# Token scores in row tiles of 64, rows moved inside the chip, and a new order of a pair's end

## The diff under test

Token scores: K and Q are drained without masks, three heads of 40 rows in a column. TensorE multiplies one head at a time, over 40 rows, in two row tiles that begin at partitions 0 and 64, one for each scores bank. Heads whose rows do not begin there are brought there by eight transfers per pair from SBUF to SBUF (`q_moved`, `k_moved`, `k_tail_moved`) on SyncE's queue. The heads' order becomes `HEAD_ORDER`, and V's columns and Wout's rows follow it.

The end of a pair: QT01 goes behind the next pair's first channel scores, with `turn_stack` between V0 and V1; GpSimd picks the extra tokens (`pick_ca`), ScalarE copies unit 3's turned probabilities (`copy_turned`), and `softmax3_end` goes to the end of VectorE's body. In `project(at, 0)` the hidden product precedes `add_probs3`. The diff, cut to its core:

```diff
+HALF = 64
+TAIL_ROWS = HID - QC
+HEAD_ORDER = [0, 3, 6, 2, 1, 4, 7, 5]
...
-        k_blocks = sb("k_blocks", [KC, 2, 3, 2, KEYS])
-        k_last = sb("k_last", [KL, 2, 2, 2, KEYS])
+        q_moved = sb("q_moved", [HALF + D, 2, 4, 2 * S])
+        k_rows = sb("k_rows", [KC, 2, 2, KEYS])
+        k_tail = sb("k_tail", [TAIL_ROWS, 2, 2, KEYS])
+        k_moved = sb("k_moved", [HALF + D, 3, 2, KEYS])
+        k_tail_moved = sb("k_tail_moved", [HALF + D, 2, 2, KEYS])
         v_sb = sb("v_sb", [S, 2, 2, HID])
         m = sb("m", [S, 2 * HT])
...
+            def move_k_tail(filled, par):
+                sp.wait_ge(d_drained, filled)
+                sp.dma_start(k_tail_moved[HALF:HALF + D, par], k_tail[D:2 * D, par]) \
+                    .then_inc(k_tail_in_place, 16)
+
+            def move_k(filled):
+                sp.wait_ge(d_drained, filled)
+                sp.dma_start(k_moved[HALF:HALF + D, 0:2], k_rows[D:2 * D]).then_inc(k_in_place, 16)
+                sp.dma_start(k_moved[0:D, 0], k_rows[2 * D:KC, 0]).then_inc(k_in_place, 16)
+                sp.dma_start(k_moved[HALF:HALF + D, 2], k_rows[2 * D:KC, 1]).then_inc(k_in_place, 16)
+
+            def move_q_tail(filled, par):
+                sp.wait_ge(a_drained, filled)
+                sp.dma_start(q_moved[HALF:HALF + D, par, 2], qT[D:2 * D, par, 2]) \
+                    .then_inc(q_in_place, 16)
+
+            def move_q(filled, par):
+                sp.wait_ge(a_drained, filled)
+                sp.dma_start(q_moved[HALF:HALF + D, par, 0:2], qT[D:2 * D, par, 0:2]) \
+                    .then_inc(q_in_place, 16)
+                sp.dma_start(q_moved[0:D, par, 0], qT[2 * D:KC, par, 0]).then_inc(q_in_place, 16)
+                sp.dma_start(q_moved[HALF:HALF + D, par, 3], qT[2 * D:KC, par, 1]) \
+                    .then_inc(q_in_place, 16)
+
+            move_q_tail(RING_A.no("prologue", "QM")[0] + 1, 0)
+            move_q(RING_A.no("prologue", "QT01")[0] + 1, 0)
+            move_k_tail(RING_D.no("prologue", "KT2")[0] + 1, 0)
+            move_k(RING_D.no("prologue", "KT01")[0] + 1)
...
                 if not first:
-                    for b in range(2):
-                        sp.wait_ge(d_drained, out_made[b])
-                        store(b, before[b])
+                    sp.wait_ge(d_drained, out_made[0])
+                    store(0, before[0])
+                if more:
+                    move_k_tail(tail_out, par)
+                if not first:
+                    sp.wait_ge(d_drained, out_made[1])
+                    store(1, before[1])
                     if more:
-                        load_x(row, 1 - at.par)
+                        load_x(row, par)
                 if more and ahead:
                     sp.wait_ge(x_split, x_done)
                     load_xT(pair)
                     sp.wait_ge(ctx_split, ctx_done)
                     load_ctx(pair)
+                if more:
+                    move_q_tail(q_tail_out, par)
+                    move_k(keys_out)
+                if more and ahead:
                     sp.wait_ge(a_filled, xg_made)
                     load_xh(pair)
+                if more:
+                    move_q(q_out, par)
...
+            def pick_ca(at):
+
+                pool.wait_ge(scored, at.lin(8, 4))
+                pool.wait_ge(ctx_split, at.lin(CTX_SPLIT, 2 * CTX_SPLIT))
+                if at.kind != "first":
+                    pool.wait_ge(hs_twice, at.lin(2))
+                if at.kind != "first":
+                    pool.wait_ge(d_drained, RING_D.no(At(0, 0, 0, "first"), "CA1")[0] + 1)
+                for j in range(4):
+                    rows = slice(32 * j, 32 * j + 32)
+                    gp.tensor_copy(ca_now[rows, :, j, :],
+                                   ca_rows[rows, bass.ds(at.lin(2, 2), 2), :]).then_inc(picked, 1)
+                    pool.wait_ge(picked, at.lin(4, j + 1))
+
...
                 if at.kind != "last":
+                    pick_ca(at)
                     stack_m(at)
                 pool.wait_ge(d_drained, RING_D.no(at, "PV2")[0] + 1)
...
+            def copy_turned(n):
+
+                for half in range(2):
+                    act.wait_ge(turned_full, n * 2 + (half + 1))
+                    copy(probsT[0:KEYS, 4 * half:4 * half + 4, :],
+                         turned[half][0:KEYS, :].rearrange("k (h q) -> k h q", h=4)) \
+                        .then_inc(turned_out, 1)
+
             def body(at):
                 more, first = at.kind != "last", at.kind == "first"
...
                 if not first:
                     values_before(at, 0)
                     values_before(at, 1)
+                exps_turned(unit(at, 0))
                 if more:
                     high_ctx(at)
-                exps_turned(unit(at, 0))
                 if not first:
                     high_hidden(at, 0)
-                    copy_probs3(at)
                 copy_tiles(at, 0)
                 if not first:
                     high_hidden(at, 1)
+                    copy_probs3(at)
                 exps_turned(unit(at, 1))
                 exps(unit(at, 2), 0, KEYS)
...
                     front(at, "XG")
                     exps3(at)
                 exps(unit(at, 3), 1, KEYS)
+                copy_turned(unit(at, 3))
                 if not more:
                     exps3(at)
                 if more:
...
                 par = 0 if at == "prologue" else 1 - at.par
                 src = piece(at, name)
                 if name == "KT01":
-                    for j in range(3):
-                        for c in range(2):
-                            ins = v.tensor_scalar(
-                                k_blocks[:, c, j],
-                                src[0:KC, c * 2 * KEYS:(c + 1) * 2 * KEYS]
-                                    .rearrange("p (b k) -> p b k", b=2),
-                                hmask[:, 0, j, 0:1], None, ALU.mult)
+                    ins = copy(k_rows[:].rearrange("p c b k -> p (c b k)"), src[0:KC, 0:4 * KEYS])
                 elif name == "KT2":
-                    for j in range(2):
-                        ins = v.tensor_scalar(
-                            k_last[:, par, j],
-                            src[0:KL, 0:2 * KEYS].rearrange("p (b k) -> p b k", b=2),
-                            hmask[0:KL, 0, j, 0:1], None, ALU.mult)
+                    ins = copy(k_tail[:, par].rearrange("p b k -> p (b k)"),
+                               src[0:TAIL_ROWS, 0:2 * KEYS])
                 else:
                     ins = copy(m_rows[:, :, :, :],
                                src[:, 0:2 * S].bitcast(BF16)
...
                 if first:
                     late(at, 2)
                 if more:
-                    softmax3_end(at)
-                    pick_ca(at.lin(2, 2))
                     front(at, "MsT")
                 norm(at, 2)
-                turned_copy(unit(at, 3), KEYS)
                 if more:
                     maxima(unit(at, 4), S)
                     split_max(at.next(), 0)
...
                 else:
                     last_hidden(0)
                 norm(at, 3)
-                if not more:
-                    softmax3_end(at)
+                softmax3_end(at)
...
                     if name == "KT2":
                         pe.wait_ge(ctx_split, split(CTX_SPLIT))
                     for i, k in enumerate((0, 1) if name == "KT01" else (2,)):
-                        rows = KL if k == 2 else KC
+                        rows = TAIL_ROWS if k == 2 else KC
                         last = passes(dst[0:rows, i * 2 * KEYS:(i + 1) * 2 * KEYS], C_PASSES,
...
             def token_scores(at, b):
                 tok = slice(b * S, (b + 1) * S)
-                for half, runs in enumerate((((0, 0, 3), (1, 0, 1)), ((1, 1, 2), (2, 0, 2)))):
-                    col = 0
-                    for c, j, heads in runs:
-                        width, rows = heads * KEYS, KL if c == 2 else KC
-                        keys = k_last[:, at.par] if c == 2 else k_blocks[:, c]
-                        last = mm(scores[half][:, col:col + width], qT[0:rows, at.par, c, tok],
-                                  keys[:, j:j + heads, b, :],
-                                  start=True, stop=True)
-                        col += width
-                    last.then_inc(scored, 1)
+                low, high = slice(0, D), slice(HALF, HALF + D)
+                q_low = [qT[low, at.par, c, tok] for c in range(3)] + [q_moved[low, at.par, 0, tok]]
+                k_low = [k_rows[low, 0, b], k_rows[low, 1, b], k_tail[low, at.par, b],
+                         k_moved[low, 0, b]]
+                q_high = [q_moved[high, at.par, c, tok] for c in range(4)]
+                k_high = [k_moved[high, 0, b], k_moved[high, 1, b], k_tail_moved[high, at.par, b],
+                          k_moved[high, 2, b]]
+                for k in range(4):
+                    for half, qs, ks in ((0, q_low, k_low), (1, q_high, k_high)):
```

(69 more changed lines are left out.)

## The computation

```python
enc, ca = ctx[:, :124], ctx[:, 124:]
hs = mha(x @ Wq, enc @ Wk, enc @ Wv)            # 128 x 124 scores per head
ca_q1 = einsum('btc,th->bch', ca, Wq_ca)[:, indices]    # indices: 128 of 192
ca_hs1 = mha(ca_q1, x, x)                       # 128 x 128 scores per head
ca_hs2 = mha(ca_hs1 @ Wq, ca @ Wk_ca, ca @ Wv_ca)       # 128 x 4 scores per head
out = (hs + ca_hs2) @ Wout + b_out + x
```

## Baseline

| | us |
|---|---|
| median of 3 runs (266.4 to 270.07) | 267.62 |
| the profiled execution's own time | 265.44 |
| its span in the profile | 263.6 |
| PE busy in the span | 222.4 (84%) |
| DVE busy | 197.3 (75%) |
| ACT busy | 116.9 (44%) |
| POOL busy | 53.8 (20%) |

### One profiled run, no edit

The page is one execution under the profiler, slowest core; times in us unless marked ns, Lnnn a source line. Parts: engine busy times, 40 slices in busy tenths (PEclk is TensorE's granted clock), DMA queues, the critical chain, the costliest instruction groups (busy, mean ns, idle before and its releaser), DMA issues.

```text
span 263.6 us, 5751 instructions
## 1 busy us (share of the span) xinstructions
PE 222.4 (84%) x1788; PEld 195.8 (74%) x1802; DVE 197.3 (75%) x548; ACT 116.9 (44%) x422; POOL 53.8 (20%) x138
## 2 busy tenths in 40 slices
PE   0279689999379998999799979997999799989784
PEld 0269566989278986799588968896879677976683
DVE  2875957888554987699686988698869785988583
ACT  3235626162406454627342754374447345525551
POOL 3330170205000350033202340134003500300000
PEclk9999968999959997999799999999999889999999
DMA  7993221029902500152005100510051003000101
GB/s 235 246 263 121 56 64 39 2 68 208 179 2 85 175 0 2 51 153 57 0 25 174 56 0 25 174 56 0 25 174 56 0 0 99 0 0 2 50 0 52
DMA packets 12181, 19.61 MB, mean 74 GB/s; under 512 B 1462, under 2 KB 8470, under 8 KB 12166
## 3 DMA queue, kind: packets, MB, share of 16 engines
q1 hardware_dynamic: 11343, 18.30, 25.2%
q10 hardware_dynamic: 823, 1.11, 1.5%
HBM read 14.17 MB, written 2.62 MB: 64 GB/s over the span
## 4 chain that ended last, share of the span: by engine, by line
DVE 37%; PE 32%; issue 10%; ACT 10%; DMA 4%; SPq 4%; another core or an unknown queue 1%; DVEq 1%; ACTq 0%; POOL 0%
DVE neg_max L819 7%; ACT probs L627 7%; DVE k_blocks L799 4%; PE bank_d L1071 4%; SPq L404 4%; PE scores L1226 3%; DVE ca_less L706 3%; PE bank_a L1076 3%; DVE scores L882 3%; PE bank_d L1122 2%; PE scores L1071 2%; DMA wca_t<-in_Wq_ca 2%; DMA vw_stack<-vw_part 2%; PE bank_d L1076 2%; PE bank_d L1322 2%
## 5 line engine op out<-in xcount | busy, mean ns | idle before, releaser
L627 ACT ACTIVATE probs<-scores,neg_max 128x124 f32<-128x124 f32 x128 | 44.5, 377 | 12.8 <-DVE neg_max L819 12.8
L819 DVE TENSOR_REDUCE neg_max<-scores 128x4 f32<-128x512 f32 (+1 forms) x64 | 40.7, 675 | 4.4 <-PE scores L1198 2.7
L1076 PE MATMUL bank_a<-xT_r,wq_r 128*120 128x256 f32 (+1 forms) x192 | 28.7, 302 | 11.4 <-DVE xT_r L734 11.4
L616 ACT ACTIVATE probsT<-turned 128x512 f32<-128x512 f32 x32 | 17.4, 594 | 46.3 <-remote 39.2
L1076 PEld LDWEIGHTS bank_a<-xT_r,wq_r 128*120 128x120 f32 (+1 forms) x192 | 25.4, 193 | 12.9 <-issue 12.7
L1269 PE MATMUL bank_d<-v_sb,probsT 124*128 124x40 f32 x256 | 31.3, 278 | 0.0
L1269 PEld LDWEIGHTS bank_d<-v_sb,probsT 124*128 124x128 f32 x256 | 30.7, 192 | 0.0
L627 ACT ACTIVATION_READ_ACCUMULATOR probs<-scores,neg_max 128x1 f32 x128 | 28.3, 221 | 0.0
L1226 PE MATMUL scores<-k_blocks,qT 120*128 120x372 f32 (+2 forms) x96 | 24.2, 389 | 0.0
L1322 PE MATMUL bank_d<-wout_r,hsT_r 128*128 128x320 f32 x128 | 24.2, 330 | 0.0
L451 POOL TENSOR_TENSOR m_parts<-m,zeros 128x64 bf16<-128x64 f32 x7 | 2.2, 321 | 104.1 <-ACT m L523 104.1
(11 more groups left out here) (134 smaller groups left out, 417.5 us busy)
## 6 DMA issues: line engine op xcount, KB each, us to landing
xT<-in_x_cols SPq DMA_DIRECT2D x8, 384.0 KB, 3.9
x_h<-in_x_heads SPq DMA_DIRECT2D x8, 360.0 KB, 3.6
x_sb<-in_x SPq DMA_DIRECT2D x8, 320.0 KB, 3.3
vw_stack<-vw_part SPq DMA_DIRECT2D x16, 160.0 KB, 4.7
out<-out_sb SPq DMA_DIRECT2D x16, 160.0 KB, 1.8
ctxT<-in_ctx_cols SPq DMA_DIRECT2D x8, 256.0 KB, 3.9
wqT<-in_WqT ACTq DMA_DIRECT2D x1, 506.2 KB, 7.4
wq<-in_Wq ACTq DMA_DIRECT2D x1, 480.0 KB, 4.8
```

Source lines behind the costliest of these rows:

```text
L616: nc.scalar.activation(probsT[:, 4 * half:4 * half + 4, :], turned[half].rearrange("k (h q) -> k h q", h=4), ACT.Exp) \
L627: last = nc.scalar.activation(probs[:, h, 0:keys], scores[half][:, k * keys:(k + 1) * keys], ACT.Exp, bias=neg_max[:, h:h + 1], accum_out= ...
L819: v.tensor_reduce(neg_max[:, 4 * half:4 * half + 4], scores[half][:, 0:4 * keys].rearrange("q (h k) -> q h k", h=4), AX.X, ALU.max, negate ...
L1076: ins = mm(dst, stationary(w, half, c), moving(w, half, c), start=first and i == 0, stop=last and i == len(steps) - 1)
```

## Measured

Slower: a run takes 7.4% more time than it did.

The changed kernel takes 289.34 us (median of 4 runs, 285.24 to 290.0), the kernel before 268.85 us (median of 4). The ratio is 1.0744, with a 95% interval of 1.0558 to 1.093: slower, where 266 us in a range of 257 to 273 was forecast. The profiled execution took 289.26 us, and its span is 287.5 us against 263.6 us before.

What follows compares the result with a forecast made beforehand. In a steady pair of 26.85 us TensorE rarely rests, its waits coming from VectorE and ScalarE. 267.6 - 2 (seven pairs) + 3 (between pairs 0 and 1) - 2.5 (prologue, last pair) gave about 266 us, range 257 to 273.

Steps and rivals of the forecast that it cites:

- The transfers between the first pairs: Between pairs 0 and 1: vw_stack's sixteen transfers wait behind Q's moves, 4.6 us later, a net cost of 3 us.
- The 1.6 us that the prediction took back: Between pairs 0 and 1: about 1.6 us returns because the hidden product now precedes the product needing the transfers.
- A gain of 0.3 us in a steady pair: Steady pair: most savings are given back, leaving 0.3 us gained per pair, 2 us over seven pairs.
- token scores: TensorE's block product in a steady pair: shrinks some 0.9 us per sequence, 1.8 us per pair, if row tiles run side by side.
- KT01's drain: VectorE in a steady pair: 2.39 us of masking gives way to copies estimated at 0.7 us.
- the wait of 1.04 us for the placed maxima: TensorE before the first turned scores: this 1.04 us wait should close, as QT01, about 2 us, fills the stretch.
- A wait for ScalarE's exponentials: Second half of a pair: turn_probs waits for them, since QT01 no longer covers them; no separate size given.
- VectorE's softmax: Between norm(3) and the next maxima: the extra tokens' softmax end, 1.2 us, makes the hidden states' second turning wait.
- The prologue and the last pair give 2.5 us: Kernel's two ends: the prologue's shorter masking and the last pair together save 2.5 us.
- The strongest other way: Each pair: TensorE sets the length, 1.8 us of token scores come out whole, about 256 us; faster by over 2%: 0.33.

## Looking back

### Why the prediction was wrong

**Main cause.** The order of waits around the row tiles costs the 20.5 us: with two places of it changed the loss is gone, and the row tiles stay. First, SyncE's queue moves Q before it issues the sixteen transfers of vw_stack, and the move waits for QT01, which the new order computes late; TensorE then waits 9.31 us for them, where it waited 4.67 us. With the transfers put ahead of that move, and nothing else changed, the kernel took 276.56 us, not 289.34. Second, at each pair's start the hidden states' second turning waits 1.9 us for GpSimd and VectorE. With ScalarE's context split and the softmax's end put back to their places there, the kernel took 276.81 us. With both it took 267.28 us, where the kernel before took 269.78 us beside it. Part of each gain is TensorE's clock, which these runs do not separate from the waits.

**The transfers between the first pairs: the mechanism was right, the size was off.** The prediction saw that vw_stack would wait behind the moves of Q, and put it 4.6 us later, 3 us net. It began 11.6 us later, and the second pair grew by 7.2 us. Two things make up the 11.6 us: the parts of vw themselves were ready 2.9 us later (60.4 against 57.5 us), for which the prediction had no term, and the queue then held the transfers for 8.7 us. The forecast's 4.6 us is what a QT01 in its old place costs: with the row tiles and their moves alone, in the order of the kernel before, QT01 was drained at 59.81 us, the transfers began 4.6 us late and the second pair grew by 2.7 us. In the new order QT01 was drained at 66.76 us, and it is these 7 us that were mis-sized. The 1.6 us that the prediction took back, for the hidden product now standing ahead of the one that needs vw_stack, could not cover them.

**A gain of 0.3 us in a steady pair: the step that failed.** That was the forecast for each pair. At a granted clock of 1.00 a pair took 27.6 to 27.8 us against 26.9 to 27.0 before, a loss of 0.7 us. The gains in the sum held: token scores fell from 1.92 to 1.16 us per sequence (a gain of 0.9 forecast, 0.76 measured), KT01's drain from 2.39 to 0.66 us, and the wait of 1.04 us for the placed maxima closed. A wait for ScalarE's exponentials, which the prediction named, came with 0.73 us. The prediction also named VectorE's softmax as what would delay the second turning. It missed the longer chain beside it: ScalarE's context split came after the exponentials, GpSimd's split of the context after that, and GpSimd's copy of hidden states last of all, 0.64 us after VectorE was done. Putting back ScalarE's order alone gave 281.93 us with a wait still at 1.6 to 2.1 us, now for VectorE; with both chains put back it was 0.5 to 0.7 us.

**No term for TensorE's clock.** The sum took every product at the speed that it had before. In the trace after, two of the five middle pairs ran at a mean granted clock of 0.89 (1.00 is full speed) and took 30.4 us where the others took 27.7, so 2.7 us each, in two falls to 0.50: one after the wait of 1.95 us, one in the later wait of 0.73 us. The last stretch ran at 0.73 and took 33.35 us where 26.74 at 1.00 stood before. In the profiled executions the mean fell from 0.954 to 0.892. The same two waits stood in the three pairs that kept 1.00, so a new wait can have this second price and need not; the prediction counted only the first.

**The prologue and the last pair give 2.5 us: wrong in sign.** The changed kernel was 1.4 us behind at the first pair's start and 3.2 us at the second's. The first of these says little: the other runs of its variants came there at 30.0 to 32.0 us, the kernel before at 30.4 and the change at 31.9. The last stretch took 6.6 us more, with some 17 us of it at half the clock. In the last pair TensorE waits 1.99 us for ScalarE, where it was 1.47 us. Filling that one wait with unused products did not change the time (268.1 us): the clock fell at a later wait. It did so too in three kernels where that wait was not filled. In the traces every kernel with the row tiles took 30.5 to 33.4 us in the last stretch, at 0.73 to 0.84, also the one with the row tiles alone; what brings the clock down there is not settled.

**The strongest other way was also wrong.** It had the time at 256 us, if the 1.8 us per pair of token scores came out whole. With the row tiles alone, in the order of the kernel before, the kernel took 273.42 us, 1.6% slower than before, with its steady pairs at 27.3 us: the products are shorter, but each pair has a dip of the clock (0.94) and TensorE waits elsewhere. Its trace shows 2.7 us more in the second pair, where the moves delay vw_stack (a wait of 7.91 us), and 5.2 us in the last stretch, at 0.78. Row tiles in the old order with the transfers ahead of the moves were not tried.

### What to carry to other kernels

When transfers are added to a queue, list what stands behind them and what each of them waits for: one transfer with a late producer holds back all that follow, and here putting sixteen transfers ahead of it made the kernel 12.8 us faster. When work is moved between engines, walk every chain that ends in the next common wait, also those through engines that are mostly idle; GpSimd was busy for 23% of the span and set the pair's start. And where TensorE is nearly full, price a new wait twice: the wait itself, and the work after it, which may run at half the clock.

### What the runs showed of the hardware

- Products of 40 rows in two row tiles run side by side, with their weight loads: the two tiles' instructions begin 0.01 us apart, and eight pairs of them took 1.16 us.
- The granted clock fell from 1.00 to 0.50 after waits of 1.95 us in two of five like pairs, and in the same two pairs again in a wait of 0.73 us; the other three had the same waits and kept 1.00. It stayed at 0.50 for some 3 us each time in a middle pair, and for about 17 us (266.4 to 283.5) in the last stretch, in which TensorE was busy nearly throughout.
- Issuing sixteen transfers from SyncE's queue took 10.5 us in the change, a median of 0.61 us each and gaps between them, more than twice the median 4.3 us from issue to landing of one of them.
